# An attention and feed-forward layer on eight cores: the order of the first sequence's projections is changed

### What does this kernel compute?

```python
def reference(L0_attn_x, L0_attn_head_dim_mask, L0_attn_w_q, L0_attn_w_k, L0_attn_w_v, L0_attn_w_o,
              L0_ffn_kernel, L0_ffn_bias, L0_ffn_a, L0_ffn_b):
    x = L0_attn_x                                   # (16, 2048, 1024) f32
    xn = _layernorm(x, axis=-1)
    # attention, one head of 128
    q = xn @ w_q; k = xn @ w_k; v = xn @ w_v
    A = softmax(q @ k.T / sqrt(128))
    h = (A @ v) * head_dim_mask
    s = h @ w_o
    # feed-forward gate: int4-simulated kernel, bias, rank-16 addition
    scale = max(abs(kernel)) / 7
    w = clip(round(kernel / scale), -8, 7) * scale
    g = silu(xn @ w + bias + (xn @ a) @ b)
    return x + s * g
```

### What does the change do?

The order of existing work on three engines is changed for the projections of the first sequence; POOL and the DMA queue of SyncE keep their lists. On TensorE, block 7 is turned one V product earlier; Q of the second group runs ahead of the turning of blocks 8 and 9, K of the second group ahead of that of blocks 10 and 11; and two V products of the third group run ahead of its Q. On ScalarE the factors (`inverse`) and normalizations of blocks 6 and 7 move ahead of evictions, and the evictions of blocks 8 and 9, then 10 and 11, move behind those of Q and of K. VectorE's list follows, and the statistics of blocks 12 and 14 now stand ahead of low halves.

```diff
 # TensorE
         x_transposes(6)
         v_and_xa(1, 0, 0)
+        x_transposes(7)
         v_and_xa(1, 0, 1)
-        x_transposes(7)
         v_and_xa(1, 1, 0)
         v_and_xa(1, 1, 1)
+        q_proj(1)
         x_transposes(8)
         x_transposes(9)
-        q_proj(1)
         xa_transposes(1)
+        k_proj(1)
         x_transposes(10)
         x_transposes(11)
-        k_proj(1)
+        v_and_xa(2, 0, 0)
+        v_and_xa(2, 0, 1)
         q_proj(2)
-        for i in range(2):
-            for j in range(2):
-                v_and_xa(2, i, j)
+        v_and_xa(2, 1, 0)
+        v_and_xa(2, 1, 1)
         k_proj(2)
         xa_transposes(2)
 # VectorE
         xa_copy(0)
+        x_low(6)
         stats(10)
-        x_low(6)
+        x_low(7)
         va_low(1, 0)
-        x_low(7)
         stats(11)
         va_low(1, 1)
+        q_low(1)
+        stats(12)
         x_low(8)
         x_low(9)
-        stats(12)
+        xa_copy(1)
         stats(13)
-        q_low(1)
-        xa_copy(1)
+        k_low(1)
+        stats(14)
         x_low(10)
         x_low(11)
-        stats(14)
         stats(15)
-        k_low(1)
         kernel_max(0)
...
         kernel_max(1)
+        va_low(2, 0)
         kernel_max(2)
         q_low(2)
         kernel_max(3)
-        va_low(2, 0)
         va_low(2, 1)
 # ScalarE
         va_high(0, 1)
+        inverse(6)
         xT_high(4)
...
+        inverse(7)
         q_high(0)
+        normalize(6)
         xT_high(5)
-        inverse(6)
-        normalize(6)
+        normalize(7)
         k_high(0)
-        inverse(7)
-        normalize(7)
         xT_high(6)
         va_high(1, 0)
         xT_high(7)
...
         va_high(1, 1)
-        xT_high(8)
-        xT_high(9)
         inverse(10)
         normalize(10)
         inverse(11)
         normalize(11)
         q_high(1)
-        xT_high(10)
-        xT_high(11)
+        xT_high(8)
+        xT_high(9)
         inverse(12)
         x_high(12)
         inverse(13)
         x_high(13)
         k_high(1)
+        xT_high(10)
+        xT_high(11)
...
         inverse(14)
         x_high(14)
+        va_high(2, 0)
         inverse(15)
         x_high(15)
         q_high(2)
-        va_high(2, 0)
         va_high(2, 1)
         k_high(2)
```

### What did one profiled run look like?

One profiled execution on the slowest core, in us unless ns is written; L12 is line 12 of the kernel. 1 busy time (PEld: TensorE's weight loads), 2 busy tenths in 40 slices (PEclk: granted clock), 3 DMA queues, 4 the chain that ended last, 5 costly groups with the idle time before them and its releaser, 6 DMA issues.

```text
span 617.0 us, 12959 instructions; the slowest of 8 cores (613.3 to 617.0 us)
## 1 busy us (share of the span) xinstructions
PE 593.5 (96%) x4531; PEld 354.4 (57%) x4531; DVE 380.2 (62%) x617; ACT 291.2 (47%) x474; POOL 169.7 (28%) x154
## 2 busy tenths in 40 slices
PE   1898999999999999999999999999999999999996
PEld 1886665555555556555557666455555655555563
DVE  3887874767767677577744311565666656665664
ACT  3768837455465463553554421344433333344440
POOL 2500563222434335223245710002211111112203
PEclk9999999999999999999999999999999999999999
DMA  7993770978989999999995830276676678765576
GB/s 219 330 306 105 121 189 0 161 154 198 242 164 173 229 198 234 189 191 209 218 205 148 176 66 1 49 156 138 137 164 158 158 151 160 145 162 137 138 162 181
DMA packets 192880, 102.11 MB, mean 166 GB/s; under 512 B 179248, under 2 KB 179248, under 8 KB 192304
## 3 DMA queue, kind: packets, MB, share of 16 engines
q1 hardware_dynamic: 190512, 93.68, 69.6%
q10 hardware_dynamic: 2304, 7.60, 4.7%
HBM read 40.44 MB, written 16.78 MB: 93 GB/s over the span
## 4 chain that ended last, share of the span: by engine, by line
PE 92%; DVE 3%; DMA 2%; issue 1%; ACT 1%; SPq 0%; DVEq 0%; ACTq 0%
PE W L480 18%; PE W L479 18%; PE W L501 4%; PE W L503 4%; PE W L502 4%; PE PS L461 4%; PE PS L459 4%; PE PS L460 4%; PE PS L370 2%; PE PS L374 2%; PE W L485 2%; PE PS L372 2%; PE W L428 2%; PE W L430 2%; PE W L429 2%; PE W L518 2%
## 5 line engine op out<-in xcount | busy, mean ns | idle before, releaser
L480 PE MATMUL W<-q_sb,xTl 128*128 128x512 bf16 x512 | 194.1, 379 | 0.0
L479 PE MATMUL W<-q_sb,xTh 128*128 128x512 bf16 x512 | 194.1, 379 | 0.0
L1140 POOL TENSOR_TENSOR xio<-G,xio 128x1024 f32<-128x1024 f32 x31 | 73.0, 2356 | 302.7 <-DVE G L681 286.3
L966 ACT ACTIVATE A_sb<-PS,nmax 128x1024 f32<-128x1024 f32 x64 | 70.7, 1111 | 126.5 <-DVE nmax L708 126.5
L720 DVE TENSOR_TENSOR Al<-A_sb,Ah 128x1024 bf16<-128x1024 f32 x64 | 84.2, 1350 | 56.7 <-ACT Ah L942 56.7
L705 DVE TENSOR_REDUCE nm<-PS 128x1 f32<-128x1024 f32 x64 | 78.1, 1224 | 18.7 <-PE PS L461 16.8
L480 PEld LDWEIGHTS W<-q_sb,xTl 128*128 128x128 bf16 x512 | 50.1, 98 | 60.3
L479 PEld LDWEIGHTS W<-q_sb,xTh 128*128 128x128 bf16 x512 | 50.1, 98 | 60.3
L503 PE MATMUL W<-ATl,Vh 128*128 128x128 bf16 x496 | 84.7, 219 | 0.0
L502 PE MATMUL W<-ATh,Vl 128*128 128x128 bf16 x496 | 84.7, 219 | 0.0
L501 PE MATMUL W<-ATh,Vh 128*128 128x128 bf16 x496 | 84.7, 219 | 0.0
(11 more groups left out here) (148 smaller groups left out, 953.2 us busy)
## 6 DMA issues: line engine op xcount, KB each, us to landing
xio<-x SPq DMA_DIRECT2D x32, 512.0 KB, 4.1
y<-xio SPq DMA_DIRECT2D x31, 512.0 KB, 3.1
xin<-x SPq DMA_DIRECT2D x20, 512.0 KB, 7.9
xin<-x ACTq DMA_DIRECT2D x12, 512.0 KB, 4.4
arena<-kern SPq DMA_DIRECT2D x4, 1024.0 KB, 10.9
ATh<-Ah SPq DMA_TRANSPOSE x64, 3.8
ATl<-Al SPq DMA_TRANSPOSE x64, 3.7
xio<-va SPq DMA_DIRECT2D x1, 576.0 KB, 11.8
```

The costliest lines, as they stand in the source:

```text
L479: e.matmul(ps, xT_chunk(xTh, c, b), mv_, start=c == 0, stop=False)
L480: e.matmul(ps, xT_chunk(xTl, c, b), mv_, start=False, stop=False)
L966: e.activation(A_sb[:, h * 1024:(h + 1) * 1024], PS[:, h * 1024:(h + 1) * 1024], Act.Exp, bias=nmax[:, i:i + 1], scale=1.0, accum_out=asum ...
L1140: e.tensor_tensor(xio[b % 2], G[b % 2][:, :], xio[b % 2], Alu.add).then_inc(g_out, 1)
```

### What were the times without the change?

| | before |
|---|---|
| median of 3 runs | 621.19 us (616.56 to 730.1) |
| profiled execution: time | 618.52 us |
| profiled execution: span of the slowest core | 617.0 us |
| spans of the 8 cores | 613.3 to 617.0 us |
| granted clock of the cores | 0.998 to 0.999 |
| PE busy | 593.5 us (96%) |
| DVE busy | 380.2 us (62%) |
| ACT busy | 291.2 us (47%) |
| POOL busy | 169.7 us (28%) |
| chain that ended last | PE 92%, DVE 3%, DMA 2% |

### Did it help?

Run time went up by 0.79%.

The changed kernel takes 623.76 us (median of 6 runs, 622.4 to 624.44) against 619.76 us before, measured beside it. The ratio of the two is 1.0079, with a 95% interval of 1.0056 to 1.0102: slower by 0.8%, clear of noise, within 2%. One run of the kernel before took 730.1 us in a slow state of the chip; it counts in the median, but not in the ratio, which compares fast runs. The profiled execution has a span of 621.8 us on its slowest core.

The account below looks back on a forecast made before the run. TensorE, busy 593.5 of 617.0 us, was taken to bound the kernel; 3.2 us lost ahead of the third group's Q against 0.7 us gained put 2.5 us on the profiled 618.5: 621.0 us, range 616.3 to 626.0.

Parts of the forecast that it names:

- the 0.72 us removed ahead of block 6: TensorE idle time ahead of block 6's transposes: goes, but waits again at the second group's last V product, starting about 48.4 us.
- 3.2 us forecast: Loss on TensorE ahead of the third group's Q, which starts at about 70.5 us instead of 67.3.
- begun at 58.1 us: ScalarE's x_high of blocks 12 and 13, from 60.95 to 68.05 us before, now ends at 65.2.
- The steps from K's eviction to Q: After 65.2 us: K eviction, low K until 66.6, block 14's statistics 1.3, two low halves 2.4; Q at about 70.5.
- the rest follows unchanged: Everything behind the wait on TensorE only shifts with its list, 2.5 us later, with no further cost.
- 2.5 us more on TensorE: TensorE's list ends later by this: 3.2 us lost ahead of the third group's Q against 0.7 us gained.
- 0.7 us gained: TensorE's 0.66 us idle ahead of block 9's transposes goes, because the second group's Q now runs there.
- within 2%: Whole kernel's time stays within 2% of before: chance 0.97; faster by over 2% 0.01, slower by over 2% 0.02.
- The way to a time that is not slower: ScalarE reaches blocks 12 and 13 earlier, halves of 10 and 11 come in time, gain stays: 617.2 us; no chance given.

### Why was the prediction wrong?

The main cause: the change put ScalarE's eviction of blocks 10 and 11 behind the splitting of blocks 12 and 13, so that TensorE stood 5.4 us ahead of Q of the third group and came out of the wait at half its clock. With that eviction and the one of K moved ahead of the splitting of block 13, and nothing else changed, the wait was 1.4 us, the clock stayed up, and the kernel took 620.35 us, 1.0008 of the kernel before (0.9987 to 1.0029), against 1.0079 for the changed one.

- **The mechanism was right.** The prediction named this wait and what holds it: TensorE ahead of Q of the third group, for the low halves of blocks 10 and 11, held by ScalarE and by the statistics of block 14. With the statistics alone moved behind the low halves the wait was 3.9 us, with ScalarE's evictions alone moved 1.4 us: ScalarE held more of it. The prediction also said that the 0.72 us removed ahead of block 6 would be lost again ahead of the second group's last V product. That held in part: the wait there grew from 1.05 to 1.53 us, and the change was 1.4 us ahead at the second group's low-rank turning, where the forecast counted 0.7.
- **The size of the wait was wrong: 3.2 us forecast, 5.4 us measured.** The step that failed is that ScalarE's two splits, "begun at 58.1 us", would "end at 65.2", in 7.1 us as before. They took 8.4 us: ScalarE idled twice in them, 0.58 us for the statistics of block 12 and 0.91 us for those of block 13, because VectorE's list now puts Q's low half ahead of the first and two low halves and a copy ahead of the second. The steps from K's eviction to Q took 5.7 us where the forecast had 5.3. Counted from each core's first V product, since cores begin at different times, Q so began at 53.8 us and not at the 52.2 of the forecast. The other 0.6 us of the longer wait is no loss: TensorE came to it earlier (48.4 us against the 49.0 of the forecast).
- **What followed the wait was left out.** The forecast put what follows the wait at nothing ("the rest follows unchanged"), and that failed: Q took 7.2 us instead of 5.2 on the slowest core, because the granted clock fell to 1.2 GHz while TensorE waited. With the wait filled by matmuls whose result is overwritten, and Q starting at the same moment, Q took 5.2 us and the kernel 621.88 us, 1.9 us less.
- **The sum.** Forecast was 2.5 us more on TensorE (3.2 us of wait less 0.7 us gained). Adding the 1.6 us by which Q began later than forecast, and 1.3 to 2.0 us for six to nine matmuls at the lower level, gives 5.4 to 6.1 us; the stages of the median core show 5.6 us, and the timed runs 0.79%, 4.9 us.
- **The time on which the forecast stood.** It gave 621.0 us, 2.5 us over the profiled 618.5; measured beside the kernel before (619.76 us) the changed one took 623.76 us. The range, 616.3 to 626.0, held it, being wider than the effect, and "within 2%" held too. But 621.0 lies below the 621.19 us median given for the kernel before, so as a statement on the change it forecast no difference, where a clear one was measured.
- **The way to a time that is not slower**, halves that come in time, is not what happened. (Its 617.2 us counts 1.3 us of gain, where the forecast's own working keeps 0.7; with that it is 617.8.) Where it was made to happen, by mending both ScalarE's and VectorE's order, the wait ahead of Q vanished and the kernel still took 620.33 us (1.0023 of before, 1.0003 to 1.0042) and not 617.2: 2.5 us of new wait stood at the low-rank turning of the third group, behind VectorE's maxima of the kernel weights. VectorE is busy almost without a gap from there back to 59 us: its list is the next bound, which the forecast did not price. In that stretch a multiplication took 2.0 us instead of 0.75, beside a subtraction on GpSimd.
- Not tried: to move the maxima as well, or to keep that multiplication away from GpSimd's subtraction; that VectorE's list is the bound there is read from its rows alone. Whether the order of the change then beats the kernel before stays open; up to the second group it is 1.4 us ahead.

### What carries over to other kernels?

When one engine's list is reordered to close small idle times, follow each operand of the next product through the lists of the engines that evict it, their own waits included: here 1.4 us of gaps were closed and one wait of 5.4 us was opened, since an eviction stood behind 8 us of work for a later group. Price a wait of several us on TensorE at more than its length, for the matmuls behind it can start at the lower clock (here 1.3 to 2.0 us more); a wait that is cut only in part may give back little (here 5.4 to 3.9 us, and no gain in time). And before counting a removed wait as gain, look at which engine is without gaps in the next stage: the wait may only move there.

### What did the runs show of the hardware?

Waits of 1.5 us and less on TensorE left the granted clock at its upper level in the changed kernel and in the run with ScalarE's order mended; one of 2.5 us let it fall on five of eight cores, one of 5.4 us on all eight. With the wait cut from 5.4 to 3.9 us by VectorE's order alone, six cores ran more matmuls at the lower level (11 to 14 against 6 to 9), one ran 8 and one none: Q's earlier start did not bring the upper level back earlier (57.2 us after the first V product in the median of the seven cores, against 56.7 us in that of the eight).

VectorE's multiplication of the output weights by the mask took 0.75 us in the kernels before and after, and 2.39 us in the run with ScalarE's order mended, where it fell into a subtraction on GpSimd (timelines of VectorE and GpSimd of that run). With both orders mended it took 2.02 us, with VectorE's alone 1.86 us, beside such a subtraction too.

```profile
69.77 2.39 DVE L788 TENSOR_SCALAR G<-G,maskf 128x1024 f32<-128x1024 f32 x1
```

```profile
69.48 2.13 POOL L1119 TENSOR_TENSOR xl<-xin,xh 128x1024 bf16<-128x1024 f32 x1 [1.26 <-ACT xh L902]
```

GpSimd ends at 71.61 us, and VectorE 0.55 us later. The Trainium skill, "SBUF — State Buffer", section "SBUF: two separate sides", says that some instructions of VectorE need a port pair that it shares with GpSimd, and that whichever engine starts first holds it for the whole instruction while the other waits; these rows agree, with 1.64 us. Not every instruction of VectorE is held so: in the same run the statistics and the maxima that ran beside GpSimd's subtraction at 66.08 us took 1.28 and 2.29 us, as elsewhere. VectorE's later work came later by those 1.64 us, which is more than the 1.0 us that TensorE then waited for it; that the wait would go without them is an estimate, and no run shows it.
